# Score rows padded to 128, the down product in two banks, and 60 unread products in a transformer block

### What is the reference?

```python
def block(x):                                   # x [8, 256, 256]
    h = layernorm(x)
    q, k, v = (split_heads(h @ W.T) for W in (Wq, Wk, Wv))
    s = einsum("bhsd,bhjkd->bhsjk", q, k_blocks) * 0.25     # 8 blocks of 32 keys
    s = where(diagonal_block & (key > query), -inf, s)
    w = softmax(s, axis=-1) * (block_of_key <= block_of_query)   # a softmax in each block
    x = x + (einsum("bhsjk,bhjkd->bhsd", w, v_blocks) / (w.sum() + 1e-6)) @ Wo.T
    h = layernorm(x)
    score, ids = top2(softmax(h @ router.T)); score /= score.sum()
    gate, up = h @ gate_up[e]                   # for each expert e, columns 0::2 and 1::2
    return x + sum(score[e] * ((up * silu(gate)) @ down[e]) for e in ids)
```

### Which lines change?

- `sel` and `st_sb` have 128 rows in place of 24. GpSimd clears them once at the start, the rows behind 24 stay zero, and the sb products run over all 128 rows.
- The down product of each half of the tokens has a bank of its own and starts it itself; the one-row product that opened the bank is gone.
- 60 products, 128 x 384, bfloat16, that nobody reads, are put ahead of seven units: 24 ahead of xT0, 7 ahead of q0, 2 ahead of xT1, 13 ahead of q1, 5 ahead of xT2, 8 ahead of sT7 and 1 ahead of sb7. They write the bank of the unit that follows, which overwrites them. Those ahead of xT0 read `mpart`, which GpSimd clears first; the others read the tables.
- The unit lists of all engines and the deal of the banks are new. In PV the wait for the bank stands ahead of the other waits.

```diff
 POOL_ORDER = """
-    z0.0 ln0 ln1 z0.1 qP0.0 kP0.0 qP0.1 kP0.1 ln2 qP1 kP1 ms0.0 ms0.1 qP2 ln3 kP2 ms1 ln4 qP3 kP3 ms2 res0 top0
-    hp0.0-1 hl0.0-1 hp0.2-3 hl0.2-3 res1 ln5 hp0.4 hl0.4 hp0.5-6 qP4 hl0.5-6 hp0.7 kP4 hl0.7 ms3 top1 hp1.0-1
...
+    z0.0 ln0 qP0.0 ln1 kP0.0 qP0.1 kP0.1 z0.1 ln2 qP1 kP1 ms0.0 ln3 ms0.1 qP2 kP2 ms1 ln4 qP3 res0 kP3 ms2 top0
+    hp0.0-1 hl0.0 hp0.2 hl0.1 hp0.3 hl0.2-3 res1 qP4 hp0.4-5 hl0.4-5 hp0.6 hl0.6 kP4 ms3 hp0.7 hl0.7 top1 ln5
...
 PE_ORDER = """
-    xT0 k0.0 q0.0 k0.1 q0.1 v0 xT1 q1 k1 v1 xT2 A0.0-7 q2 mh0.0-1 k2 B0.0-2 PV0.0-1 mh0.2 B0.3 PV0.2 mh0.3
-    B0.4-5 A1.0 PV0.3 A1.1-5 PV0.4 A1.6-7 PV0.5 B0.6-7 xT3 PV0.6-7 mT1 v2 q3 k3 oT0 A2.0-2 wo0 A2.3-7 B1.0-2
-    PV1.0-1 B1.3 mT2 PV1.2 x2T0 B1.4-5 PV1.3 rt0 B1.6-7 PV1.4-7 v3 sT0 B2.0 sb0.0 gu0.0-1 sb0.1 gu0.2-3 oT1
...
+    xT0 q0.0 k0.0 q0.1 k0.1 v0 xT1 q1 k1 v1 xT2 A0.0-3 q2 A0.4-7 mh0.0-1 k2 B0.0-2 PV0.0 mh0.2-3 PV0.1 B0.3
+    PV0.2 B0.4 PV0.3 B0.5 PV0.4 B0.6-7 A1.0-2 xT3 PV0.5 A1.3-5 PV0.6 A1.6 PV0.7 A1.7 v2 mT1 oT0 q3 A2.0-1 wo0
+    A2.2-4 k3 A2.5 B1.0-2 PV1.0-1 x2T0 A2.6-7 B1.3 PV1.2 rt0 B1.4 PV1.3 B1.5 PV1.4 mT2 B1.6-7 PV1.5-6 sT0 xT4
+    PV1.7 sb0.0 gu0.0 sb0.1 v3 gu0.1-2 sb0.2 gu0.3 oT1 gu0.4 A3.0 sb0.3 A3.1 wo1 gu0.5 A3.2 B2.0 q4 A3.3 gu0.6
+    PV2.0 A3.4 B2.1 gu0.7 A3.5 PV2.1 k4 B2.2 x2T1 A3.6-7 B2.3 PV2.2 rt1 B2.4 PV2.3 B2.5 mT3 PV2.4 B2.6-7 PV2.5
...
 BANKS = """
...
+UNREAD = """
+    xT0.0*24 q0.0*7 xT1.0*2 q1.0*13 xT2.0*5 sT7.0*8 sb7.0*1
 """
 
 
@@ -182,9 +190,8 @@
     bank, before, last = {}, {}, {}
     for stage, b, k in units(PE_ORDER):
         if stage == "dn" and k:
-            bank[stage, b, k] = bank[stage, b, 0]
             continue
-        for n in (2 * k, 2 * k + 1) if stage in ("A", "B") else (k,):
+        for n in (0, 1) if stage == "dn" else (2 * k, 2 * k + 1) if stage in ("A", "B") else (k,):
             user = bank[stage, b, n] = next(digits)
             if user in last:
                 before[stage, b, n] = last[user]
@@ -193,6 +200,7 @@
 
 
 BANK, BEFORE = deal()
+N_UNREAD = {next(units(word)): int(n) for word, n in (entry.split("*") for entry in UNREAD.split())}
 
 
 def preln_block_attention_moe(nc, x, wqkv, wo, wr, wgu, wdn, consts, tables, blocks, selc, out, parts_d, max_d):
@@ -222,7 +230,7 @@
         before = cst[:, 152:216].rearrange("p (a b) -> p a b", a=NE)
         tables_b = sb("tables_b", [P, 3, P], BF16)
         ident_b, mask_a, mask_b = (tables_b[:, n, :] for n in range(3))
-        sel = sb("sel", [MAX_ROWS, NE, P], BF16)
+        sel = sb("sel", [P, NE, P], BF16)
         minus_half = sb("minus_half", [P, TT], F32)
 
         x_sb = sb("x_sb", [P, TT, H], F32)
@@ -268,7 +276,7 @@
         score = sb("score", [P, TT, NE], F32)
         spart = sb("spart", [P, TT, NPART, NE], BF16)
         srest = sb("srest", [P, TT, NE], F32)
-        st_sb = sb("st_sb", [MAX_ROWS, S], BF16)
+        st_sb = sb("st_sb", [P, S], BF16)
         sbc = sb("sbc", [P, NE, S], F32)
         th = [sb(f"th{n}", [P, S], F32) for n in range(2)]
         gsil = [sb(f"gsil{n}", [P, S], F32) for n in range(2)]
@@ -285,7 +293,8 @@
         hi_split, lo_split = sem("hi_split"), sem("lo_split")
         wr_loaded, wr_split = sem("wr_loaded"), sem("wr_split")
         tables_loaded, blocks_loaded = sem("tables_loaded"), sem("blocks_loaded")
-        half_set = sem("half_set")
+        first_cleared = sem("first_cleared")
+        half_set, rows_cleared = sem("half_set"), sem("rows_cleared")
         waits_met = sem("waits_met")
         v_cleared = sem("v_cleared")
         x_loaded, xres_loaded = sem("x_loaded"), sem("xres_loaded")
@@ -354,7 +363,8 @@
 
                 ind = blocks.bitcast(BF16).unsqueeze(1).to_broadcast([MAX_ROWS, NH, S])
                 sp.dma_start(KS[n][DOT_ROWS:STACK, :, :], ind).then_inc(blocks_loaded, 16)
-            sp.dma_start(sel[:, :, :].rearrange("p e n -> p (e n)"), selc.bitcast(BF16)).then_inc(sel_loaded, 16)
+            sp.wait_ge(rows_cleared, 1)
+            sp.dma_start(sel[0:MAX_ROWS, :, :].rearrange("p e n -> p (e n)"), selc.bitcast(BF16)).then_inc(sel_loaded, 16)
 
             for stage, b, k in units(SP_ORDER):
                 if stage == "w":
@@ -475,7 +485,9 @@
                     bank = bank_of("sT", b)[:, :].bitcast(BF16)
                     act.wait_ge(ready["sT"], at(b, 1, 1))
                     wait(act, ready["sb"], at(b, 4))
-                    nc.scalar.copy(st_sb[:, :], bank[0:MAX_ROWS, 0:S]).then_inc(drained["sT"], 1)
+                    if b == 0:
+                        act.wait_ge(rows_cleared, 2)
+                    nc.scalar.copy(st_sb[0:MAX_ROWS, :], bank[0:MAX_ROWS, 0:S]).then_inc(drained["sT"], 1)
                 if stage == "bS":
                     bank = bank_of("sb", b, k)
                     act.wait_ge(ready["sb"], at(b, 4, k + 1))
@@ -496,6 +508,9 @@
 
         @block.gpsimd
         def _(pool):
+            nc.gpsimd.memset(mpart[:, :, :, :], 0.0).then_inc(first_cleared, 1)
+            nc.gpsimd.memset(sel[:, :, :], 0.0).then_inc(rows_cleared, 1)
+            nc.gpsimd.memset(st_sb[:, :], 0.0).then_inc(rows_cleared, 1)
             nc.gpsimd.memset(minus_half[:, :], -0.5).then_inc(half_set, 1)
             nc.gpsimd.memset(nmax[:, NC_:16, :], 0.0).then_inc(half_set, 1)
             pool.wait_ge(half_set, 2)
@@ -747,10 +762,10 @@
                                                           in1=sbc[:, k, :], op0=ALU.mult, op1=ALU.mult)
                     last.then_inc(drained["gu"], 1)
                 if stage == "dx":
-                    bank = bank_of("dn", b)
+                    bank = bank_of("dn", b, k)
                     dve.wait_ge(ready["dn"], at(b, NE, NE))
                     dve.wait_ge(x1_done, at(b, TT, TT))
-                    nc.vector.tensor_tensor(x1[b % 2][:, k, :], bank[:, H * k:H * (k + 1)], x1[b % 2][:, k, :], ALU.add)\
+                    nc.vector.tensor_tensor(x1[b % 2][:, k, :], bank[:, 0:H], x1[b % 2][:, k, :], ALU.add)\
                         .then_inc(drained["dn"], 1)
 
         @block.tensor
@@ -779,20 +794,34 @@
                 elif s == "wo":
                     pe.wait_ge(x1_done, at(b, TT, TT))
                 elif s == "dn":
-                    pe.wait_ge(drained["dn"], at(b, TT, TT))
+                    pe.wait_ge(drained["dn"], at(b, TT, k + 1))
                 elif s == "mT":
                     pe.wait_ge(drained["mT"], b)
                 else:
                     pe.wait_ge(drained[s], at(b, PER.get(s, 1), k + 1))
 
-            pe.wait_ge(consts_loaded, 16)
+            def unread_products(stage, b, k):
+
+                if stage == "xT" and b == 0:
+                    pe.wait_ge(first_cleared, 1)
+                    src = mpart[:, 0, :, :]
+                else:
+                    pe.wait_ge(tables_loaded, 16)
+                    src = tables_b[:, :, :]
+                for n in range(N_UNREAD.get((stage, b, k), 0)):
+                    pe.matmul(bank_of(stage, b, k)[:, 0:3 * P], src[:, 0, :], src.rearrange("p a n -> p (a n)"),
+                              start=True, stop=True)
+
             for stage, b, k in units(PE_ORDER):
-                if stage in SHARED:
+                if stage in SHARED and stage != "dn":
                     bank = bank_of(stage, b, k)
-                    if stage != "dn" or k == 0:
-                        wait_until_free(stage, b, k)
+                    wait_until_free(stage, b, k)
+                    if (stage, b, k) in N_UNREAD:
+                        unread_products(stage, b, k)
                 if stage in ("xT", "oT", "x2T"):
                     src, done, n = {"xT": (xn, xn_done, TT), "oT": (o_sb, o_done, 16), "x2T": (xn2, xn2_done, TT)}[stage]
+                    if stage == "xT" and b == 0:
+                        pe.wait_ge(consts_loaded, 16)
                     pe.wait_ge(done, at(b, n, n))
                     for kt in range(KT):
                         for t in range(TT):
@@ -870,10 +899,12 @@
                         pe.matmul(bank[:, S:SC], ident_b, mask_b, start=False, stop=True)\
                             .then_inc(b_ready, 1)
                 if stage == "PV":
+                    wait_until_free("PV", b, k)
+                    if (stage, b, k) in N_UNREAD:
+                        unread_products(stage, b, k)
                     if k == 0:
                         pe.wait_ge(drained["v"], at(b, 1, 1))
                     pe.wait_ge(exp_done, at(b, NH, 2 * k + 2))
-                    wait_until_free("PV", b, k)
                     for n in range(2):
                         v = VB[b % 2]
                         o = bank_of("PV", b, k)[:, NC_ * VW * n:NC_ * VW * (n + 1)]
@@ -929,20 +960,16 @@
                                               lambda a, kt: (x2_h, x2_l)[a][:, kt, :], range(KT), True, True)
                     last.then_inc(ready["gu"], 1)
                 if stage == "dn":
-                    if b == 0 and k == 0:
-                        pe.wait_ge(sel_loaded, 16)
```

(83 more changed lines are left out.)

8 lines of the change are left out of this document (added), and 12 rows, old and new, of the table BANKS.

### What did one profiled run look like?

How to read it: one execution, slowest core, us unless ns; L and a number is a source line. 1 busy time by engine, 2 the same in 40 slices (tenths; PEclk the granted TensorE clock), 3 DMA queues, 4 the chain that set the end, 5 groups by cost and what they waited for, 6 DMA issues and landing times.

```text
span 428.3 us, 10156 instructions
## 1 busy us (share of the span) xinstructions
PE 399.1 (93%) x3650; PEld 375.9 (88%) x3650; DVE 319.5 (75%) x882; ACT 182.6 (43%) x406; POOL 173.6 (41%) x318
## 2 busy tenths in 40 slices
...
DMA packets 30120, 33.41 MB, mean 78 GB/s; under 512 B 2744, under 2 KB 24888, under 8 KB 29904
## 3 DMA queue, kind: packets, MB, share of 16 engines
...
## 4 chain that ended last, share of the span: by engine, by line
PE 79%; DVE 6%; DMA 6%; POOL 3%; SPq 3%; issue 2%; ACT 0%; DVEq 0%; POOLq 0%
PE bank L762 39%; PE bank L882 17%; DMA KS<-parts_d 3%; PE bank L867 3%; PE bank L835 3%; DMA x_sb<-x 3%; DVE nmax L654 3%; SPq L393 2%; PE bank L918 2%; PE bank L799 2%; PE bank L870 2%; PE bank L869 1%; PE bank L868 1%; PE bank L838 1%; PE bank L836 1%
## 5 line engine op out<-in xcount | busy, mean ns | idle before, releaser
L882 PE MATMUL bank<-VB,PT 128*128 128x68 f32 x768 | 94.0, 274 | 0.0
L882 PEld LDWEIGHTS bank<-VB,PT 128*128 128x128 f32 x768 | 90.2, 192 | 0.1
L468 ACT ACTIVATE PT<-bank 128x384 f32<-128x384 f32 x128 | 55.5, 489 | 78.2 <-PE bank L870 45.9
L586 POOL TENSOR_TENSOR hid<-gsil,ups 128x256 f32<-128x256 f32 x64 | 48.1, 755 | 98.9 <-DVE ups L746 95.1
L762 PE MATMUL bank<-x_h,wgu_h 128*128 128x256 f32 x256 | 76.0, 297 | 0.0
L762 PE MATMUL bank<-x_l,wgu_h 128*128 128x256 f32 x256 | 71.9, 281 | 0.0
L762 PE MATMUL bank<-x_h,wgu_l 128*128 128x256 f32 x256 | 71.8, 280 | 0.0
L654 DVE TENSOR_REDUCE nmax<-bank 128x12 f32<-128x384 f32 x128 | 63.0, 550 | 7.3 <-PE bank L838 7.3
L744 DVE SCALAR_TENSOR_TENSOR gsil<-th,bank 128x256 f32<-128x256 f32 x64 | 26.7, 418 | 40.6 <-ACT th L491 38.9
L592 POOL TENSOR_TENSOR hid_l<-hid,hid_h 128x256 fp32r<-128x256 f32 x64 | 46.7, 736 | 24.0 <-ACT hid_h L495 24.0
L665 DVE TENSOR_TENSOR oblk<-bank,linv 128x192 f32<-128x192 f32 x128 | 54.2, 502 | 2.2
...
## 6 DMA issues: line engine op xcount, KB each, us to landing
...
```

Source lines behind the costliest of these rows:

```text
L468: nc.scalar.activation(PT[k % 2][:, h % 2, :], bank_of("B", b, h)[:, 0:SC], ACT.Exp, scale=SCALE)\
L586: nc.gpsimd.tensor_tensor(hid[k % 2][:, :], gsil[k % 2][:, :], ups[k % 2][:, :], ALU.mult)\
L882: last = pe.matmul(o[:, dst:dst + PW], PT[k % 2][:, n, src:src + P], v[:, t, 2 * k + n, :], start=True, stop=True)
```

### How fast was the old version?

| what | value |
|---|---|
| time, median of 3 runs | 432.23 us (428.66 to 438.18) |
| profiled execution: time, span | 430.11 us, 428.3 us |
| TensorE (PE) busy over the span | 399.1 us (93%) |
| VectorE (DVE) busy | 319.5 us (75%) |
| ScalarE, GpSimd busy | 182.6 us, 173.6 us |
| chain that ended last, by engine | PE 79%, DVE 6%, DMA 6%, POOL 3%, SPq 3% |
| sb products (L918) | 64, mean 272 ns |
| one-row products that open the down bank (L938) | 8, mean 385 ns |
| 0 to 50 us: PE busy; 70 to 80 us: PE busy, granted clock | 28.9 us; 6.72 us, 0.83 |
| 60 to 70, 80 to 90, 100 to 150 us: DVE busy | 9.83, 9.47, 47.38 us |

### What was expected?

TensorE was taken to bound the kernel from about 80 us on. From 432.2 us, 10.5 us for its queue and 5 us for the fill were subtracted, giving about 416.5 us, 8 times in 10 between 410 and 424.

### Did it help?

The kernel now needs 3.4% less time.

The changed kernel takes 415.39 us (median of 4 runs, 413.85 to 415.95), beside 430.63 us for the kernel before (median of 4, 428.66 to 438.18). The ratio is 0.9655, with a 95% interval of 0.9592 to 0.9719: 3.4% faster, or 15.2 us by the medians. The ratios in this text are of fast runs alone, without slow ones like that of 438.18 us. The profiled executions span 414.1 and 428.3 us.

A forecast was written before the change was run, and what follows sets the result against it.

The forecast's parts named there:

- TensorE's queue: TensorE from about 80 us on: fewer rows-related hand-overs and no one-row opening save about 10.5 us, nearly all on the path.
- the fill: The start of the kernel: projections at full clock and earlier stacked loads, less what VectorE gives back, save 5 us.
- the rows: The sb pairs, 24 rows before: 0.2 to 0.25 us saved per pair, 6.4 to 8 us for 32 pairs.
- The one-row product: Opening of the down bank: removing it saves its 0.21 us stream and two hand-overs, about 0.45 us, eight times: 3.6 us.
- Both terms together: The sb pairs and the removed one-row opening in TensorE's queue: about 10.5 us saved, nearly all on the path.
- The first part: Projections at the start: unread products fill idle time ahead of them, so they run at full clock, 2 to 3 us less.
- The second part: New unit lists: stacked loads start earlier, and the 3.3 us of idle time at 70 to 80 us should shrink.
- The nine products at the end: Unread products ahead of sT7 and sb7: they lie in waits and bring nothing, as the clock is full there already.

### Why was the prediction right?

The forecast was about 416.5 us: 432.2 us less 10.5 us from TensorE's queue and 5 us from the fill, the first 80 us or so, which is 416.7 us exactly. Measured were 415.4 us, 15.2 us less than the 430.6 us before. The queue was right in mechanism and size; the fill was mostly not, and that the sum still came out so near is in part luck.

**The main cause: TensorE's queue loses time at every change between products of few and of many rows, and the change takes such products out.** Before, the pair of products that spreads the expert scores over the partitions (sb), 24 rows between float32 products of 128 rows, held the queue for 0.75 us, counted from the start of the product before it to the start of the second one after it. An even pace gives 0.47 us; with 128 rows it takes 0.47 us. The difference, 0.28 us, is called the hand-over here. With only the 24 rows put back into the changed kernel it took 421.7 us in place of 415.4 us, and the 0.75 us came back. With 64 rows it took 422.5 us and 0.75 us a pair. With only the 128 rows put into the kernel before, the span fell from 428.3 to 420.6 us at the same mean granted clock; the ratio of 0.970 (0.966 to 0.974) says some 13 us, but against runs of the kernel before at a lower clock. So the rows are worth 6.4 to 7.7 us, about half of the 15.2 us. The forecast had 6.4 to 8 us, from 0.2 to 0.25 us a pair with nearly all of it on the path. Two small errors cancel there: a pair gives 0.28 us (0.18 us where a product of 96 rows follows), and about 1 us of the sum is taken up by waits. That few rows make the hand-over is shown; why the array needs the time is not.

**The one-row product**, which opened the bank of the down product of each element. The forecast counted its stream of 0.21 us and the hand-overs around it, 0.45 us eight times, 3.6 us. The product put back alone cost 3.7 us, 419.1 us in place of 415.4 us, and 0.51 us in the queue.

**Both terms together.** The kernel without unread products took 417.4 us; with 24 rows and the one-row product put back on top it took 428.4 us. That is 11.0 us, beside 10.5 us in the forecast. Nearly all of it lands on the end because TensorE has little idle time to absorb it: it was busy for 100.0 of the 100 us from 250 to 350 us, before and after. What separated few rows from data type was visible in advance: a bfloat16 product of 96 rows follows a float32 one of 128 rows after 0.12 us, the pair of 24 rows only after 0.21 us.

**The fill, 5 us, was wrong in one part and is unsettled in the other.** The step said that the projections would run at the full clock, for 2 to 3 us, and that the new lists would start the stacked loads earlier and shrink the idle time at 70 to 80 us. The first part held for the clock: without the unread products the median was 2.0 us higher, and the products of the second element ran at a granted clock of 0.58 (23 to 27 us) where they have 1.00 with them. But the profiled executions with and without them are equally long (414.1 and 414.0 us), so these 2 us are not settled. The scores of the first element (A) began no earlier, at 31.4 us with them and 30.4 us without, and the lower clock came then, after a wait of 2.9 us (0.69 from 30 to 35 us). At the router product of the first element the kernel with them was 2.3 us ahead, at that of the last element 0.4 us. The second part failed: the lists with all else undone took 428.4 us, a ratio of 0.9997 (0.995 to 1.004). The stacked loads of the third element did start earlier, at 60.2 us in place of 66.6 us. It bought nothing that can be measured, since the idle time mostly changed its reason: TensorE then waited 2.6 us for the block maxima from GpSimd, and it was busy for 45.9 us from 50 to 100 us beside 46.6 us before. The first transpose also moved from 6.6 to 10.9 us, because VectorE's new list takes a weight chunk before the first layernorm. Over the whole span TensorE stood idle for 29.2 us before and for 29.9 us in the changed kernel without the unread products: what was gained is busy time (399.1 to 384.1 us), not waiting. The 2.2 us between the new lists alone (428.4 us) and the kernel before (430.6 us) lie within what the kernel before varies, 425.4 to 436.0 us on one chip.

**The nine products at the end brought nothing**, as far as the trace tells: from the last router products of the last element to its score transpose it is 5.4 us in both kernels (399.4 to 404.8, 386.8 to 392.2), and the clock was full there before, as the forecast said. They were not tried alone.
